# Attention kernel: the next head group's row maxima taken in exponential tiles 1 to 13 instead of 3 to 15, and transposed in tile 16 instead of 17

**Trace summary.** How to read it: one execution, slowest core, us unless ns; L and a number is a source line. 1 busy time by engine, 2 the same in 40 slices (tenths; PEclk the granted TensorE clock), 3 DMA queues, 4 the chain that set the end, 5 groups by cost and what they waited for, 6 DMA issues and landing times. The chain is left out here.

```text
span 2501.3 us, 31374 instructions
## 1 busy us (share of the span) xinstructions
PE 1835.7 (73%) x11932; PEld 1092.0 (44%) x11932; DVE 1394.9 (56%) x2758; ACT 799.6 (32%) x946; POOL 550.9 (22%) x517
## 2 busy tenths in 40 slices
PE   7537887888788888878888887879882299998000
PEld 7313433443444444344434434434442288887000
DVE  3565666675676667567666766667736711111433
ACT  2103344434334433433443343435450111111000
POOL 0400310220031022003102200310000433331776
PEclk9958999989899999989999899989996599999555
DMA  0142142215305221530532133152201023422655
GB/s 22 63 100 58 18 99 64 43 56 84 75 12 119 64 43 56 85 74 12 119 64 43 56 71 74 26 115 47 53 25 51 4 73 97 93 83 72 180 175 157
DMA packets 115320, 176.66 MB, mean 71 GB/s; under 512 B 15140, under 2 KB 99876, under 8 KB 108854
## 3 DMA queue, kind: packets, MB, share of 16 engines
q1 hardware_dynamic: 95990, 139.20, 24.0%
q0 software_dynamic: 9984, 27.28, 4.7%
q10 hardware_dynamic: 9216, 8.39, 1.0%
HBM read 104.92 MB, written 69.38 MB: 70 GB/s over the span
## 5 line engine op out<-in xcount | busy, mean ns | idle before, releaser
L836 DVE TENSOR_REDUCE mx<-ring 128x1 f32<-128x512 f32 (+3 forms) x1216 | 731.6, 656 | 437.9 <-PE ring L1027 387.0
L732 ACT ACTIVATE probs<-st 128x1024 f32<-128x1024 f32 x576 | 580.1, 1023 | 721.3 <-PE st L1052 573.2
L1023 PE MATMUL ring<-ks,qs 96*128 96x512 bf16 (+3 forms) x1536 | 431.7, 340 | 80.8 <-DMA ks<-parts 36.5
L1049 PE MATMUL st<-qs,ks 98*128 98x512 bf16 (+3 forms) x1536 | 408.6, 344 | 62.3 <-DMA qs<-mT 49.7
L1063 PE MATMUL pv<-probs,vals 128*32 128x512 f32 (+3 forms) x3072 | 319.9, 538 | 0.6 <-ACT sums L744 0.6
L1023 PEld LDWEIGHTS ring<-ks,qs 96*128 96x128 bf16 x1536 | 152.1, 99 | 309.6 <-DVE mx L836 141.5
L1049 PEld LDWEIGHTS st<-qs,ks 98*128 98x128 bf16 x1536 | 154.4, 103 | 202.1 <-DMA qs<-mT 86.6
L1052 PE MATMUL st<-b 128*128 128x128 bf16 x1024 | 202.4, 229 | 0.0
L1027 PE MATMUL ring<-b 128*128 128x128 bf16 x1024 | 199.1, 224 | 0.0
L669 POOL COPY vals<-vnext 128x512 f32<-128x512 f32 x32 | 29.0, 910 | 658.8 <-PE pv L1063 248.5
L1063 PEld LDWEIGHTS pv<-probs,vals 128*32 128x32 f32 x3072 | 84.4, 115 | 168.3 <-issue 161.6
(11 more groups left out here) (173 smaller groups left out, 2193.2 us busy)
## 6 DMA issues: line engine op xcount, KB each, us to landing
parts<-parts_sb SPq DMA_DIRECT2D x32, 768.0 KB, 3.8
ks<-parts SPq DMA_DIRECT2D x192, 128.0 KB, 7.7
qs<-parts SPq DMA_DIRECT2D x32, 384.0 KB, 5.2
yslot<-ys SPq DMA_DIRECT2D x40, 256.0 KB, 2.1
h_rows<-h SPq DMA_DIRECT2D x8, 1024.0 KB, 4.4
qs<-parts SPq DMA_DIRECT2D x32, 256.0 KB, 7.4
hp<-h_rows SPq DMA_DIRECT2D x8, 1024.0 KB, 11.5
h<-hp SPq DMA_DIRECT2D x8, 1024.0 KB, 4.5
```

The source lines that it names most:

```text
L732: nc.scalar.activation(dst, src, ACT.Exp, scale=SCALE).then_inc(exp_done, 1)
L836: nc.vector.tensor_reduce(dst, src, AX.X, ALU.max).then_inc(ring_freed_dve, 1)
L1023: mm = nc.tensor.matmul(bank[:, n * w:(n + 1) * w], qs[0:STACK, (NG * b + g) % NBUF, h_, P * i:P * (i + 1)], ks[0:STACK, (NG * b + g) % NB ...
L1049: mm = nc.tensor.matmul(tile[:, o + col:o + col + w], ks[0:STACK + 2, (NG * b + g) % NBUF, h_, P * j:P * (j + 1)], qs[0:STACK + 2, (NG * b ...
```

**Starting point.**

| what | value |
|---|---|
| time, median of 3 | 2512.12 us |
| the profiled execution, time and span | 2503.12 us, 2501.3 us |
| granted TensorE clock, mean | 0.876 |
| TensorE matmul busy | 1835.7 us, 73% |
| VectorE, ScalarE, GpSimd busy | 1394.9, 799.6, 550.9 us |
| row maxima on VectorE (L836) | 1216 reduces, 731.6 us |
| exponentials on ScalarE (L732) | 576, 580.1 us |

**Task.**

```python
h = tok(x)                                # embedding beside a projected spectrum, (8, 1024, 256)
h = h + attn(layernorm(h))                # 16 heads of 16, rotary, causal softmax
h = h + moe(layernorm(h))                 # 8 experts, top 2
# inside attn:
scores = jnp.einsum('bqhd,bkhd->bhqk', q, k) / math.sqrt(D)
scores = jnp.where(causal[None, None], scores, -jnp.inf)
probs = jax.nn.softmax(scores, axis=-1)
out = jnp.einsum('bhqk,bkhd->bqhd', probs, v)
```

**Change tried.** Maxima begin with tile 1 (before: 3) and are still spread over 13 tiles, about three banks in each; so tiles 14 and 15 have none now, and tiles 1 and 2 have. The split and the transposition of the maxima come in the first tile of the last step (16) instead of the second (17). Nothing else in the program differs.

```diff
-MAX_FROM, MAX_TILES = 3, 13
+MAX_FROM, MAX_TILES = 1, 13
...
 def max_turned(s, k, pre):
     g, t = divmod(s, NSTEP)
-    return g + 1 if (t, k) == (NSTEP - 1, 1) and (g + 1 < NG or pre) else None
+    return g + 1 if (t, k) == (NSTEP - 1, 0) and (g + 1 < NG or pre) else None
```

**After the run.** Run time went up by 0.6%.

The changed kernel took 2527.98 us (median of 10 runs, 2522.69 to 2535.66) against 2513.02 us for the kernel before (10 runs): 1.006 times as long, with a 95% interval of 1.0046 to 1.0074. The forecast was 2459 us in a range of 2415 to 2503 us, so the measured time lies outside the range and the sign was wrong. The profiled execution took 2527.52 us (span 2525.7 us) at a mean granted TensorE clock of 0.861 instead of 0.876. TensorE's busy time went from 1835.7 to 1865.7 us, for the same 11932 matmuls. Each trace is one execution: that of the kernel before took 2503.12 us, 9.9 us less than its median, that of the changed kernel is at its median, so sums taken from the two traces differ by more than the medians do.

What follows compares the result with a forecast made beforehand. TensorE was taken as the busiest engine where the change acts, stopping at every group boundary. Terms 25 + 18 + 28 - 18 gave 53 us faster: 2459 us, range 2415 to 2503.

Steps and rivals of the forecast that it cites:

- three waits of TensorE: At group boundaries for split maxima and for maxima rows, and at tile 3 of a sequence: 25, 18 and 28 us less.
- Wait of TensorE before it transposes the maxima: Over 31 group boundaries, VectorE reaches the split earlier without maxima in tiles 14 and 15: 25 us off 79.1 us.
- Wait of the first score tile for the rows of maxima: After the transposition, one score tile runs while the DMA travels; longest waits from queued rows shrink: 18 us off 49.7.
- Wait at tile 3 of a sequence, where VectorE waits for the token DMA of the next: Six earlier banks, about 0.65 us each, fill 4 of the 6.73 us, seven times: 28 us less.
- The output norm's chain of small dependent vector operations: Second group: variance chain, some 20 operations, about 5 us, falls among maxima; seven times 2 to 3 us, 18 us more.
- The way to a slower kernel that the forecast named: Fourth group's unloaded stacks plus full variance chain: some 11 us in seven sequences, half that gained, about 2550 us; slower: 0.07.

**Why the prediction was wrong.**

The main cause: in the third head group of the six middle sequences the moved maxima meet two other things on VectorE, the output norm's normalisation (eight operations of 0.41 us) and rotary work. TensorE stalls behind them and spends more of the group at 1.2 GHz instead of 2.4 GHz. The third groups (each from the issue of its maxima-rows DMA to that of the next group, added up over eight sequences in one trace) grew from 375.8 to 414.4 us, more than the whole loss of 15 us, while the first groups became 22.9 us shorter. With the maxima and the transposition of the third group alone put back the kernel took 2483.05 us, 0.985 times the time before; with only the normalisation moved to the second group it took 2497.15 us, while the same move in the kernel before gave 2517.11 us. In the first sequence, where the third group has no normalisation, and in the last, where it has no rotary work, it did not grow (42.47 to 42.04 and 45.14 to 43.72 us). So the meeting with the normalisation is shown to be what turns the gain into a loss. That the loss runs through a stall and the clock is read from the traces, not tried by itself.

The step of the forecast that failed: it took 71 us off three waits of TensorE, which shrank by 3 us together, and it put the third group at nothing, which cost 38.6 us.

How much of it is clock: a stretch's length times one minus its mean granted clock is the time that the lower clock can have cost in it. Over the third groups of sequences 2 to 7 that is 4.4 us of 48.0 us a group before and 10.3 us of 54.8 us after (means; so 43.6 and 44.5 us without it). Of the 6.8 us more, 5.9 go with the clock. Up to a quarter of this lay in the second groups before: time at the lower clock behind the 6.2 us wait at their end now falls into the third, and by the same reckoning the second groups went from 23.0 to 13.4 us, the third from 32.9 to 69.3 us, all eight sequences added up. Over the whole of attention, where the cuts do not matter, it is 126.1 of 1656.7 us before and 163.8 of 1677.1 us after: without the clock the change would be some 17 us faster, an estimate from these four numbers that takes TensorE to be what attention waits for throughout. It is rough, since each trace is a single execution, and that of the kernel before was 9.9 us under its median. The Trainium skill, "TensorE: Matmul & The Clock Gate", section "Terms", reckons the penalty of the throttle in the same way, time at the lower clock times what is lost of it; here the estimate fits within one program, where third groups of the same work took 46.4 us at 0.97 and 57.3 us at 0.80 (1.4 and 11.5 us by this reckoning, 10.1 of the 10.8 us between them).

Step by step:

- *Wait of TensorE before it transposes the maxima, 25 us less.* It went from 79.1 to 75.3 us. The forecast took the reduces that VectorE runs ahead of the split of the maxima into two parts for its cause. The split waits for something else: VectorE must first scale the half that TensorE transposes last (L1088). With the reduces gone it only sits idle, as the trace after shows:

```profile
1064.55 0.26 DVE L863 RECIPROCAL rec<-ring 128x16 f32<-128x16 f32 x1 [2.13 <-PE ring L1088]
...
1066.24 0.22 PE L1034 MATMUL ring<-b,mparts 128*64 128x128 bf16 x1 [1.05 <-issue]
```

  1.05 us, where it was 1.04 us before. The waits at the first boundary of a sequence, between its first and second group, fell from 2.48 to 1.85 us. The seven of 6.2 us at the second boundary, 43 of the 79.1 us, became 6.41 us each: there GpSimd's rotary operations stretch the split itself (last section), and no reduce stands in the way.

- *Wait of the first score tile for the rows of maxima, 18 us less.* It went from 49.7 to 53.6 us. The short waits of 0.79 us at the boundary between two sequences did go, as forecast. But most of the total are the waits at the third boundary (38.7 us before, 49.2 us after), where the rows follow nine loads of the next sequence in the same DMA queue. Before and then after:

```profile
1228.75 0.42 SPq L573 DMA_DIRECT2D ks<-parts  x1
1231.20 0.54 SPq L579 DMA_DIRECT2D qs<-mT  x1
...
1238.36 0.61 PE L1049 MATMUL st<-qs,ks 98*128 98x512 bf16 x1 [5.59 <-DMA qs<-mT]
```

```profile
1248.66 0.42 SPq L573 DMA_DIRECT2D ks<-parts  x1
...
1249.12 0.54 SPq L579 DMA_DIRECT2D qs<-mT  x1
...
1257.87 0.61 PE L1049 MATMUL st<-qs,ks 98*128 98x512 bf16 x1 [7.15 <-DMA qs<-mT]
```

  The rows are issued 0.46 us after the start of the last load's issue instead of 2.45 us, and TensorE starts on the tile 8.8 us after their issue instead of 7.2 us. Being ready sooner, right behind those loads, bought a longer wait.

- *Wait at tile 3 of a sequence, where VectorE waits for the token DMA of the next, 28 us less.* It went from 46.6 to 43.3 us. The six earlier banks did run there, but into VectorE's idle time at the start of the group (7.38 us before its first reduce, 4.29 us after), and the one-hot operation still waited 4.47 us for its DMA (5.92 us before); TensorE waited 5.42 instead of 6.73 us.

- *The output norm's chain of small dependent vector operations, now among maxima in the second group, 18 us more.* The second groups grew by 2.6 us in all, part of it four layernorm operations that moved in from the first groups, while a score tile moved out into the third. As far as these sums tell, the cost was over-sized.

- *The way to a slower kernel that the forecast named*, maxima in tiles 1 and 2 that meet operands not yet loaded in the fourth group, together with that chain, some 11 us in seven sequences, is not what happened: the fourth groups grew by 2.2 us in all.

- *What was left out.* The third group has normalisation in its first tiles and the narrow router product (matmuls of 8 columns) later on, and the forecast put no cost there. It also took a stall of TensorE at its own length; here it was followed by time at half the clock, 12 us around a product that took 7.00 instead of 3.75 us.

Open is which pattern of stalls brings the clock down: with the earlier maxima alone TensorE had gaps of a similar share 12 us into the third group (busy for 1.8 to 1.9 of 3 us), and the clock was at 1.00 in the slice after; with the normalisation moved in the kernel before, TensorE was busy for 1.29 of 3 us in one slice of three of the sequences, and the clock was at 1.00 in the slice after as well. So a stall of this size does not always bring the clock down. That the transposition's share comes from rotary work pushed across the boundary was not tried by itself.

**What to carry to other kernels.**

Before work is moved into tiles that look empty, list what the same engine does in those tiles in every repetition of the loop, not in one: here the first group gained, two hardly changed and the third lost, and leaving that one as it was made a loss of 0.6% a gain of 1.5%. Read a wait's releaser two steps back before pricing it, since taking away the work next to it may only uncover another wait. And compare busy time for the same instruction count: when it grows, the granted clock of each stretch says more than the list of waits.

**What the runs showed of the hardware.**

In the third group of the fifth sequence after the change, the granted clock fell to 0.50 at about 1222 us though no idle time of TensorE's matmuls in the 15 us before was longer than 1.56 us, and came back only after 12 us at 0.50, in which the profile has the matmuls busy for 3.00 of every 3.00 us. The Trainium skill, "TensorE: Matmul & The Clock Gate", section "A second HAM failure mode: psum-queue depth-cycling", tells of a kernel whose clock swings because TensorE idles briefly and often between groups of matmuls; the traces here agree as far as they go. In one program (the changed kernel with wide matmuls added to the router product) the clock fell inside the third group of one sequence and not in that of another, 57.3 and 46.4 us.

The split's four small VectorE operations took the length of GpSimd's two-input rotary operations when both ran. At the second boundary, VectorE and then GpSimd in the trace after:

```profile
1187.97 1.18 DVE L843 TENSOR_TENSOR mx<-mx 128x16 f32<-128x16 f32 x1
1189.18 1.25 DVE L845 CAST mparts<-mx 128x32 bf16<-128x32 f32 x1
1190.46 1.28 DVE L847 TENSOR_TENSOR mrest<-mx,mparts 128x32 f32<-128x32 f32 x1
1191.78 1.21 DVE L850 CAST mparts<-mrest 128x32 bf16<-128x32 f32 x1
```

```profile
1187.86 1.26 POOL L494 TENSOR_TENSOR rot<-qk,rope 128x512 f32<-128x512 f32 x1
1189.07 1.26 POOL L496 TENSOR_TENSOR rot<-qk,rope 128x512 f32<-128x512 f32 x1
1190.41 1.26 POOL L498 TENSOR_TENSOR qk<-qk,rope 128x512 f32<-128x512 f32 x1
1191.63 1.26 POOL L500 TENSOR_TENSOR qk<-qk,rope 128x512 f32<-128x512 f32 x1
```

At the boundary near 1053 us in the kernel before, with GpSimd idle, the four took 0.17 to 0.24 us each; here they take 1.18 to 1.28 us and end one by one with GpSimd's, 4.9 us of the 6.41 us wait before the transposition at this boundary. The kernel before had the same there, 3.8 us of a 6.20 us wait. The Trainium skill, "GPSIMD Engine Reference", section "Key points", says that GpSimd shares its memory interfaces with VectorE, and that VectorE operations with two inputs in that memory, or in a mode that uses two ports, contend with it; the trace agrees for the two operations with two inputs. The two casts have one input each and were stretched as well; whether they ran in such a mode no run here shows.
